# Gathered blocks added between the last chunk's shared tiles; attention rows stacked on one queue in the order of need

## The chip, the core and the metric

One core of a Trainium2 chip. The metric is device microseconds from the start to the end of one execution. All times are in microseconds (us) unless marked ns; positions such as "at 262.59" count from the start of the profiled span.

## The reference

Input x is 4 x 512 x 256 (float32). Six residual steps follow each other, each on the layer norm of x:

```
x = x + 0.5 * ffn0(norm(x));  x = x + attn0(norm(x));  x = x + 0.5 * ffn0(norm(x))
x = x + 0.5 * ffn1(norm(x));  x = x + attn1(norm(x));  x = x + 0.5 * ffn1(norm(x))
```

An ffn is a mixture of experts. A router picks 2 of 8 experts (hidden width 176) for each token; in addition a shared expert (width 352 in ffn0, 704 in ffn1) runs on all tokens. Each is silu(x Wg) * (x Wu) Wd. An attention has 16 heads of width 16 over 512 tokens in each of 4 batch entries; attn0 is causal with ALiBi, attn1 is neither and has low-rank additions to its weights. Matmuls keep float32 accuracy by splitting each operand into a high and a low half and taking three products.

## The kernel before

The six steps are six phases, named f0, a1, f2, f3, a4, f5 here, each closed by a barrier over all engines. x stays on chip as 16 blocks of 128 tokens (NB = 16), four to a chunk (TT = 4, B = 4 chunks, one for each batch entry). Each engine runs its own list of instructions in order; counters (semaphores) tie the lists together.

**An ffn phase** (`ffn_phase`). Chunks 0 to 2 run through the shared expert in tiles of 128 hidden columns: T = 3 in f0 and f2, T = 6 in f3 and f5. For a tile TensorE computes gate, up (6 matmuls of 512 columns each) and, one tile late, down (12 of 256 columns). ScalarE applies silu (L626), VectorE multiplies (`hidden`, L817), ScalarE takes the high half (L632), VectorE the low half (L823). Meanwhile tokens are sorted by expert into HBM. Then 24 pairs of sorted row tiles run through the experts, the first twelve for tokens of blocks 0 to 7, the other twelve for blocks 8 to 15, and the results are stored to `sorted_y`. While the second twelve run, blocks 0 to 7 are gathered back and added. The shared expert of chunk 3 comes last; this is called the tail. TensorE is at work there on three or six tiles, and ScalarE's first silu waits until all results are stored.

In the tail GpSimd gathers blocks 8 to 15: two indirect transfers a block (L408), into a ring of four buffers (GOT = 4). The gather of block k waits until block k - 3 counts as added (`combined`). `combine(k)` is VectorE's addition of a gathered block, two multiply-adds (L846). `add_shared(3)` adds the shared expert's output of chunk 3 (L830 in f0 and f2, one operation; L835 in f3 and f5, four). Except in f5, the tail also normalises chunk 0 for the next phase: statistics at tile 0, `normalise` behind tile 1 (L114 to L124), the low half x_lo (L143) of the two turned halves at tile 2 and at the end. VectorE's list in the tail is: the tiles, the last x_lo, blocks 8 to 11, the shared output, blocks 12 to 15.

**An attention phase** (`attention_phase`). For each batch entry b, q and k are projected, split (L1398, L1483) and rearranged by transfers inside SBUF into `stack[0]` (q) and `stack[1]` (k). The stacks have two buffers, by the parity of b. `stack_rows(eng, which, b, mt)` issues the six transfers (L1089) of one tensor and one half mt of the heads, from queue `eng`, and waits for the high and low halves first. `stack_max(m)` stacks the negated maxima of scores of head group m (four groups a batch entry) into the q rows: four small transfers (L1116). `set_rows(par)` on GpSimd clears buffer par of both stacks (L1137), each memset raising `cleared` by one, and writes rows of ones and, in a1, the ALiBi rows, for which it waits on VectorE's `alibi_lo` (L1532).

TensorE's order: projections of entry 0, turns of the normalised rows of entry 1 (L133), 12 x 2 matmuls for score maxima (L1225; VectorE takes them at L1496 in a1 and L1500 in a4), then 32 slots for each batch entry. A slot holds two score matmuls (L1238), two for the maxima of a group ahead, and the probabilities' product with v (L1259). Entry b + 1 is projected in slots 8, 10, 16 and 18 (q, k of mt 0, q, k of mt 1), its norm work is in slots 7 and 9, maxima are split in slots 5, 13, 21 and 29. Before its first maxima TensorE waits for the q and k rows of mt 0 and for the set rows; before a group's first scores it waits for that group's stacked maxima. SyncE's queue stacks q and the maxima, GpSimd's stacks k.

Of the kernel before, what the change touches and what calls it, by code (L numbers as in the profile page):

```python
# [7 lines left out]
F32 = mybir.dt.float32  # L8
# [4 lines left out]
ALU = mybir.AluOpType  # L13
# [161 lines left out]
def ffn_phase(nc, sh, name, layer, dram, out, first, last):  # L175
# [6 lines left out]
    with ExitStack() as ctx:  # L182
# [139 lines left out]
        with nc.Block() as block:  # L322
            @block.sync
            def _(sp):
# [51 lines left out]
                if last:  # L376
                    for c in range(B):
                        sp.wait_ge(combined, TT * (c + 1))
                        sp.dma_start(out[:, TT * c:TT * (c + 1)], sh.x[:, TT * c:TT * (c + 1)]).then_inc(stored, 16)
                    sp.wait_ge(stored, 16 * B)  # L380
# [322 lines left out]
            def _(dve):  # L703
# [216 lines left out]
                for t in range(T):  # L920
                    k = (B - 1) * T + t
                    if t == 0 and not last:
                        ln.stats(dve, 0, B)
                    hidden(k)
                    split_hid(k)
                    if t == 1 and not last:
                        ln.normalise(dve, 0, B)
                    if t == 2 and not last:
                        ln.split_lo(dve, sh.bank, B, 0)
                if not last:  # L930
                    ln.split_lo(dve, sh.bank, B, 1)
                for k in range(HB, HB + TT):
                    combine(k)
                add_shared(B - 1)
                dve.wait_ge(added, B)
                for k in range(HB + TT, NB):
                    combine(k)


def attention_phase(nc, sh, name, layer, dram):  # L940
# [10 lines left out]
    with ExitStack() as ctx:  # L951
# [141 lines left out]
        with nc.Block() as block:  # L1093
            @block.sync
            def _(sp):
# [23 lines left out]
                sp.wait_ge(cleared, 1)  # L1119
                stack_rows(sp, 0, 0, 0)  # L1120
                stack_rows(sp, 0, 0, 1)
                stack_max(0)
                for b in range(B):
                    for g in range(G):
                        if b < B - 1 or g + 1 < G:
                            stack_max(G * b + g + 1)
                        if b == 0 and g == 0:
                            sp.wait_ge(cleared, 3)
                        if b < B - 1 and g < KT:
                            stack_rows(sp, 0, b + 1, g)  # L1130

            @block.gpsimd
            def _(pool):
# [35 lines left out]
                for mt in range(KT):  # L1169
                    stack_rows(pool, 1, 0, mt)  # L1170
                set_rows(1)
                for b in range(B):
                    add_bo(b)
                    for g in range(G):
                        if b > 0 or g > 0:
                            make_context(G * b + g - 1)
                        if b < B - 1 and g < KT:
                            stack_rows(pool, 1, b + 1, g)
# [279 lines left out]
            def _(dve):  # L1458
# [66 lines left out]

                unit = before
# [3 lines left out]
                if causal:  # L1530
                    dve.wait_ge(alibi_hi_made, 1)
                    dve.tensor_tensor(alibi_lo[:], alibi[:], alibi_hi[:].bitcast(F32), ALU.subtract).then_inc(alibi_made, 1)  # L1532
# [221 lines left out]
```

## Time and profile before

| | |
|---|---|
| median of 3 runs | 1824.2 us (1821.38 to 1831.62) |
| profiled execution | 1827.15 us, of it span 1825.3 us |
| TensorE matmul | busy 1469.6 us (81%) |
| TensorE weight load | busy 1094.3 us (60%) |
| VectorE | busy 1014.2 us (56%) |
| ScalarE | busy 759.3 us (42%) |
| GpSimd | busy 522.5 us (29%) |
| DMA | 157.76 MB, mean 86 GB/s |
| mean granted TensorE clock | 0.878 of full |

In the rows PE is TensorE's matmul, PEld its weight load, DVE VectorE, ACT ScalarE, POOL GpSimd, SPq the DMA queue of SyncE. L12 is line 12 of the kernel. A row's bracket gives the engine's idle time ahead of the operation and what ended it. The busy shares are means over phases with different limits: a number of a whole engine says little about an edit in one place.

### The profile page before, as it was taken

The page shows a single profiled execution, that of the slowest core. Times are in us where ns is not written, and L with a number is a line of the kernel's source. Part 1 is how long each engine was busy: PE and PEld are TensorE (multiplying, and loading weights), DVE is VectorE, ACT ScalarE, POOL GpSimd, SP SyncE. Part 2 cuts the span into 40 slices and gives each one's busy share as a digit, 9 for nine tenths or more (in the row PEclk, how much of TensorE's full clock was granted, in tenths as well). Part 3 has the DMA queues.
Part 4 walks back from the last instruction along what each step waited for, and adds up shares of the span by engine and source line. Part 5 has one row for each costly group of instructions (what it writes and reads, how often), then busy time and mean ns, then how long its engine had stood idle before and what let it go on. Part 6 is the DMA issues. An engine that isn't in the chain of part 4 may idle for free. (4 is left out here: it accounts for less than half of the span.)

```text
span 1825.3 us, 27806 instructions
## 1 busy us (share of the span) xinstructions
PE 1469.6 (81%) x8620; PEld 1094.3 (60%) x8620; DVE 1014.2 (56%) x2570; ACT 759.3 (42%) x1423; POOL 522.5 (29%) x474
## 2 busy tenths in 40 slices
PE   4589964899999867996668988468989998779996
PEld 3479953444444556896657988343344334668995
DVE  4755544555554275555555645367666661665553
ACT  2334431455454333443333444115655664433441
POOL 1541336021120254132354122330211202541133
PEclk9789986789998777999788999768999998979998
DMA  5234427225220223452331352253241301322543
GB/s 178 87 101 149 153 75 123 44 29 71 34 39 2 68 92 99 136 172 71 106 113 64 122 162 93 64 71 46 27 71 19 53 2 45 121 76 67 163 144 105
DMA packets 104345, 157.76 MB, mean 86 GB/s; under 512 B 17232, under 2 KB 77920, under 8 KB 104208
## 3 DMA queue, kind: packets, MB, share of 16 engines
q1 hardware_dynamic: 85328, 109.31, 21.3%
q0 software_dynamic: 18880, 46.69, 11.3%
q8 instruction: 78, 1.28, 0.3%
q14 instruction: 59, 0.48, 0.1%
HBM read 75.59 MB, written 54.53 MB: 71 GB/s over the span
## 5 line engine op out<-in xcount | busy, mean ns | idle before, releaser
L1415 ACT ACTIVATE a_probs<-pair_b 128x512 f32<-128x512 f32 (+3 forms) x512 | 234.5, 514 | 167.9 <-PE pair_b L1245 98.6
L408 POOL DMA_INDIRECT f_arena<-sorted_y,f_y_idx x128 | 123.4, 964 | 362.0 <-issue 189.1
L1238 PE MATMUL pair_b<-a_q_stack,a_k_stack 64*128 64x512 f32 (+3 forms) x512 | 190.6, 448 | 23.2 <-DMA a_q_stack<-a_max_lo 12.7
L396 POOL DMA_INDIRECT sorted_x<-rows,f_idx x128 | 128.4, 1003 | 179.0 <-DVE f_idx L768 143.5
L1225 PE MATMUL pair_a<-a_k_stack,a_q_stack 62*128 62x512 f32 (+3 forms) x334 | 148.4, 475 | 21.7 <-DVEq L1487 12.0
L68 PE MATMUL pair_a<-f_ws_hi,f_hid_hi 128*128 128x256 f32 x288 | 91.3, 317 | 70.8 <-DVE x L835 31.4
L632 ACT ACTIVATE f_hid_hi<-f_hid 128x512 fp32r<-128x512 f32 x72 | 45.5, 632 | 226.4 <-DVE f_hid L817 226.4
L68 PE MATMUL pair_b<-f_wr_hi,f_xt_hi 128*128 x384 | 137.3, 358 | 0.0
L1259 PE MATMUL bank<-a_probs,a_v_one 128*32 128x512 f32 (+3 forms) x1024 | 127.0, 572 | 5.3 <-ACT a_heads L1422 5.3
L68 PE MATMUL pair_b<-x_hi,f_ws_hi 128*128 128x512 f32 x288 | 130.0, 451 | 0.0
L70 PE MATMUL pair_b<-f_wr_hi,f_xt_lo 128*128 x384 | 129.4, 337 | 0.0
L69 PE MATMUL pair_b<-f_wr_lo,f_xt_hi 128*128 x384 | 129.2, 337 | 0.0
L1166 POOL TENSOR_TENSOR a_context<-a_heads,a_rden 128x512 f32<-128x512 f32 x32 | 40.8, 1277 | 305.9 <-ACT a_rden L1429 305.9
L1500 DVE TENSOR_REDUCE a_neg_max<-pair_a 128x1 f32<-128x512 f32 x170 | 110.2, 680 | 30.0 <-PE pair_a L1225 28.4
L69 PE MATMUL pair_b<-x_lo,f_ws_hi 128*128 128x512 f32 x288 | 125.7, 436 | 0.0
L1225 PEld LDWEIGHTS pair_a<-a_k_stack,a_q_stack 62*128 62x128 f32 x334 | 64.2, 204 | 100.0 <-issue 44.2
L70 PE MATMUL pair_b<-x_hi,f_ws_lo 128*128 128x512 f32 x288 | 123.7, 430 | 0.0
L1238 PEld LDWEIGHTS pair_b<-a_q_stack,a_k_stack 64*128 64x128 f32 x512 | 83.8, 195 | 63.5 <-ACT a_probs L1415 40.7
L68 PE MATMUL pair_a<-f_wr_hi,f_hid_hi 88*128 x384 | 117.3, 306 | 4.3 <-ACT f_hid L685 4.3
L388 POOL TENSOR_TENSOR f_wr_lo<-f_arena,f_wr_hi 128x1216 fp32r<-128x1216 f32 x32 | 89.3, 2797 | 106.8 <-ACT f_wr_hi L605 106.7
L70 PE MATMUL pair_a<-f_wr_hi,f_hid_lo 88*128 x384 | 109.0, 284 | 0.0
L69 PE MATMUL pair_a<-f_wr_lo,f_hid_hi 88*128 x384 | 108.7, 283 | 0.0
(244 smaller groups left out, 3746.8 us busy)
## 6 DMA issues: line engine op xcount, KB each, us to landing
f_arena<-sorted_x SPq DMA_DIRECT2D x192, 128.0 KB, 2.4
sorted_y<-f_hid SPq DMA_DIRECT2D x96, 256.0 KB
f_arena<-in_routed SPq DMA_DIRECT2D x32, 608.0 KB, 3.8
sorted_x<-zero SPq DMA_DIRECT2D x64, 128.0 KB, 1.7
a_q_stack<-a_qk_hi SPq DMA_DIRECT2D x64, 128.0 KB, 4.2
a_k_stack<-a_qk_hi POOLq DMA_DIRECT2D x64, 128.0 KB, 5.5
f_arena<-in_shared SPq DMA_DIRECT2D x18, 384.0 KB, 3.8
a_q_stack<-a_qk_lo SPq DMA_DIRECT2D x32, 128.0 KB, 5.1
```

Of the source, the lines that this page charges most:

```text
L68: pe.matmul(out, w_hi, x_hi, start=start, stop=False, skip_group_check=skip)
L69: pe.matmul(out, w_hi, x_lo, start=False, stop=False, skip_group_check=skip)
L70: return pe.matmul(out, w_lo, x_hi, start=False, stop=stop, skip_group_check=skip)
L388: pool.tensor_tensor(w, raw[:, n % RING, 0:width(n)], hi.bitcast(F32), ALU.subtract).then_inc(w_split, 1)
L396: pool.indirect_dma_start(out=sh.sorted_x[k // HB], out_offset=bass.IndirectOffsetOnAxis(ap=idx[:, s, k:k + 1], axis=0), in_=sh.rows[:, c ...
L408: pool.indirect_dma_start(out=got[:, k % GOT, s], out_offset=None, in_=sh.sorted_y[h], in_offset=bass.IndirectOffsetOnAxis(ap=y_idx[:, s, ...
L632: act.activation(hid_hi[:, k % 2], hid[:, k % 2], ACT.Copy).then_inc(hid_hi_made, 1)
L1225: pe.matmul(out[:, 0:end], stack[0][rows, b % 2, 2 * g + pair, q * P:(q + 1) * P], stack[1][rows, b % 2, 2 * g + pair, 0:end], start=True, ...
L1238: ins = pe.matmul(ps_scores[n % RING][:, lo:S], stack[1][rows, b % 2, 2 * g + pair, k * P:(k + 1) * P], stack[0][rows, b % 2, 2 * g + pair ...
L1259: ins = pe.matmul(ps_o[32 * j:32 * (j + 1), lo:S], v_one[:, b % 2, k, HG * g + j], probs[:, (2 * k + j % 2) % PROBS, j // 2, lo:S], start= ...
L1415: act.activation(probs[:, u % PROBS, half, lo:S], ps_scores[n % RING][:, lo:S], ACT.Exp, scale=float(HD) ** -0.5).then_inc(b_taken, 1)
L1500: dve.tensor_reduce(out, got, AX.X, ALU.max, negate=True).then_inc(a_taken, 1)
```

## The change

Three parts. In the ffn tail the pairs of blocks (8, 9), (10, 11), ... are added behind shared tiles 1, 2, ...: one pair a tile, as far as tiles and blocks go, what is left behind the last x_lo; the shared output of chunk 3 is added last, after all 16 blocks. In f5 the store of the last chunk waits for that too.

In attention all stack rows are issued by SyncE: for entry 0 in the order q, k of mt 0, q, k of mt 1, ahead of `stack_max(0)`; for later entries k behind q, at the places where q was. SyncE waits for both memsets of a buffer, not for the first alone. GpSimd's `set_rows(1)` moves behind a wait for the first stacked maxima.

VectorE makes `alibi_lo` ahead of the four q and k splits of entry 0, not behind them.

```diff
@@ ffn_phase, SyncE @@
                         sp.wait_ge(combined, TT * (c + 1))
+                        if c == B - 1:
+                            sp.wait_ge(added, B)
                         sp.dma_start(out[...], sh.x[...]).then_inc(stored, 16)
@@ ffn_phase, VectorE, tail @@
                     if t == 2 and not last:
                         ln.split_lo(dve, sh.bank, B, 0)
+                    if t >= 1:
+                        for k in range(min(HB + 2 * (t - 1), NB), min(HB + 2 * t, NB)):
+                            combine(k)
                 if not last:
                     ln.split_lo(dve, sh.bank, B, 1)
-                for k in range(HB, HB + TT):
+                for k in range(min(HB + 2 * (T - 1), NB), NB):
                     combine(k)
+                dve.wait_ge(combined, NB)
                 add_shared(B - 1)
-                dve.wait_ge(added, B)
-                for k in range(HB + TT, NB):
-                    combine(k)
@@ attention_phase, SyncE @@
-                sp.wait_ge(cleared, 1)
-                stack_rows(sp, 0, 0, 0)
-                stack_rows(sp, 0, 0, 1)
+                sp.wait_ge(cleared, 2)
+                for mt in range(KT):
+                    for which in range(2):
+                        stack_rows(sp, which, 0, mt)
                 stack_max(0)
...
                         if b == 0 and g == 0:
-                            sp.wait_ge(cleared, 3)
+                            sp.wait_ge(cleared, 4)
                         if b < B - 1 and g < KT:
-                            stack_rows(sp, 0, b + 1, g)
+                            for which in range(2):
+                                stack_rows(sp, which, b + 1, g)
@@ attention_phase, GpSimd @@
                 set_rows(0)
-                for mt in range(KT):
-                    stack_rows(pool, 1, 0, mt)
+                pool.wait_ge(max_stacked, 64)
                 set_rows(1)
...
-                        if b < B - 1 and g < KT:
-                            stack_rows(pool, 1, b + 1, g)
@@ attention_phase, VectorE @@
+                if causal:
+                    dve.wait_ge(alibi_hi_made, 1)
+                    dve.tensor_tensor(alibi_lo[:], ...).then_inc(alibi_made, 1)
                 unit = before
                 for n in range(2 * KT):
                     split_lo(unit, 0, n)
                     unit += 1
-                if causal:
-                    dve.wait_ge(alibi_hi_made, 1)
-                    dve.tensor_tensor(alibi_lo[:], ...).then_inc(alibi_made, 1)
```

## Rows read from the trace of the kernel before

**Rows 1.** Chain that ended last, its end: start us, us, what.

```profile
1817.69 2.71 DMA f_arena<-sorted_y,f_y_idx
...
1820.94 0.48 DVE x L846
```

**Rows 2.** Timeline, VectorE, tail of f0: start, us, engine, line, operation, count [idle before].

```profile
254.29 1.59 DVE L124 TENSOR_SCALAR rows<-x,ln_mv,ln_r 128x256 f32<-128x256 f32 x4
...
264.99 1.22 DVE L830 SCALAR_TENSOR_TENSOR x<-pair_a,x 128x1024 f32<-128x1024 f32 x1
...
274.27 1.00 DVE L846 SCALAR_TENSOR_TENSOR x<-f_arena,f_wts,x 128x256 f32<-128x256 f32 x2 [1.48 <-DMA f_arena<-sorted_y,f_y_idx]
```

**Rows 3.** Timeline, GpSimd: gathers in the tails of f0, f3, f5.

```profile
262.59 0.95 POOL L408 DMA_INDIRECT f_arena<-sorted_y,f_y_idx  x1 [6.54 <-DVE x L846]
...
271.55 0.95 POOL L408 DMA_INDIRECT f_arena<-sorted_y,f_y_idx  x1 [0.30 <-issue]
...
1128.03 0.95 POOL L408 DMA_INDIRECT f_arena<-sorted_y,f_y_idx  x1 [30.80 <-DMA sorted_y<-f_hid]
...
1786.12 0.95 POOL L408 DMA_INDIRECT f_arena<-sorted_y,f_y_idx  x1 [28.70 <-DMA sorted_y<-f_hid]
```

**Rows 4.** Timeline, VectorE, tails of f3 and f5.

```profile
1148.31 0.69 DVE L817 TENSOR_TENSOR f_hid<-f_hid,pair_b 128x512 f32<-128x512 f32 x1 [2.13 <-PE pair_b L70]
...
1157.45 0.69 DVE L143 TENSOR_TENSOR x_lo<-bank,x_hi 128x512 fp32r<-128x512 f32 x1 [2.85 <-ACT x_hi L139]
...
1161.72 1.66 DVE L835 SCALAR_TENSOR_TENSOR x<-pair_a,f_gate_w,x 128x256 f32<-128x256 f32 x4
...
1171.06 1.00 DVE L846 SCALAR_TENSOR_TENSOR x<-f_arena,f_wts,x 128x256 f32<-128x256 f32 x2 [1.54 <-DMA f_arena<-sorted_y,f_y_idx]
...
1805.44 0.69 DVE L817 TENSOR_TENSOR f_hid<-f_hid,pair_b 128x512 f32<-128x512 f32 x1 [2.13 <-PE pair_b L70]
```

**Rows 5.** Timeline, TensorE: two of a shared tile's twelve down matmuls.

```profile
249.94 0.28 PE L69 MATMUL pair_a<-f_ws_lo,f_hid_hi 128*128 128x256 f32 x1
...
250.06 0.29 PE L70 MATMUL pair_a<-f_ws_hi,f_hid_lo 128*128 128x256 f32 x1
```

**Rows 6.** Timeline, SyncE's and GpSimd's queues, start of a1.

```profile
289.34 2.63 SPq L1089 DMA_DIRECT2D a_q_stack<-a_qk_hi  x4
...
298.84 2.09 POOL L1089 DMA_DIRECT2D a_k_stack<-a_qk_hi  x4
```

**Rows 7.** Stretch view: stretch, length, busy PE, PEld, DVE, ACT, POOL, clock, DMA share, GB/s.

```profile
297.00:301.00 4.00, 0.03 (x1) 0.00 (x0) 3.19 (x15) 0.50 (x2) 4.00 (x9) 1.00 1.09 131
```

**Rows 8.** Tile view of the q stack, the piece issued at 289.3 alone.

```profile
DMA to landing us min/median/max: 3.5/3.5/3.5
```

**Rows 9.** Timeline, TensorE, start of a1.

```profile
305.22 1.09 PE L133 MATMUL misc<-identity,rows 128*128 128x128 f32 x4 [1.50 <-DVE x_lo L143]
...
311.49 0.48 PE L1225 MATMUL pair_a<-a_k_stack,a_q_stack 62*128 62x128 f32 x2 [5.18 <-DMA a_k_stack<-a_qk_lo]
```

**Rows 10.** Timeline, VectorE, start of a1.

```profile
300.76 0.17 DVE L119 TENSOR_SCALAR ln_u<-ln_u 128x4 f32<-128x4 f32 x1
...
306.97 0.69 DVE L143 TENSOR_TENSOR x_lo<-misc,x_hi 128x512 fp32r<-128x512 f32 x1 [1.90 <-ACT x_hi L139]
```

**Rows 11.** Timeline, VectorE, start of a4.

```profile
1205.83 5.00 DVE L119 TENSOR_SCALAR ln_u<-ln_u 128x4 f32<-128x4 f32 x1
...
1211.07 4.05 DVE L124 TENSOR_SCALAR rows<-x,ln_mv,ln_r 128x256 f32<-128x256 f32 x4
```

**Rows 12.** Timeline, GpSimd, start of a4: first of two memsets.

```profile
1203.83 3.53 POOL L1137 MEMSET a_q_stack<- 128x4096 f32 x1
```

**Rows 13.** Timeline, SyncE's queue, slot 13 of a1's first batch entry.

```profile
356.56 0.64 SPq L1116 DMA_DIRECT2D a_q_stack<-a_max_hi  x1
```

**Rows 14.** Stretch view of two stretches of a1, columns as above.

```profile
332.00:334.00 2.00, 2.00 (x13) 0.43 (x12) 1.31 (x4) 1.00 (x3) 0.00 (x0) 0.50 0.00 0
...
355.00:356.00 1.00, 1.00 (x10) 0.46 (x12) 0.14 (x1) 1.00 (x4) 1.00 (x1) 1.00 0.47 57
```

More of the change, by code:

```diff
@@ L1524, in add_output @@
                     dve.tensor_tensor(xc, banks[unit % RING], xc, ALU.add).then_inc(a_taken, 1)
+                if causal:
+                    dve.wait_ge(alibi_hi_made, 1)
+                    dve.tensor_tensor(alibi_lo[:], alibi[:], alibi_hi[:].bitcast(F32), ALU.subtract).then_inc(alibi_made, 1)
                 unit = before
@@ L1529, in _ @@
                     unit += 1
-                if causal:
-                    dve.wait_ge(alibi_hi_made, 1)
-                    dve.tensor_tensor(alibi_lo[:], alibi[:], alibi_hi[:].bitcast(F32), ALU.subtract).then_inc(alibi_made, 1)
                 for half in range(2):
```

## The prediction

> **What bounds the kernel now.** I read the page first for the engines' shares. TensorE is busy most of the span, so only what fills or shortens a stretch in which it stands still can pay. The chain of waits, followed back from the last instruction, then says which stretches those are. It ends with a gathered block and the two multiply-adds that add it [rows 1]: the kernel's last 13 us are GpSimd's gathers and VectorE's additions, with no matmul. The timelines of VectorE and GpSimd at the ends of f0, f3 and f5 show the same tail three times, and f2 repeats that of f0. The timelines of a1 and a4 show a second kind of stretch, the start of an attention phase, in which TensorE waits for stacked rows or for the normalised rows.
>
> The phases lie one after another behind a barrier, so a microsecond off the end of any is one off the sum. Six sites count: four tails and two starts.
>
> **Tail of f0 (three shared tiles).** VectorE adds blocks 8 to 15 only after its last x_lo. Block 12's gather waits for block 8's buffer, so GpSimd stands still for 6.54 us and starts it at 262.59; the eighth issue from there starts at 271.55 [rows 3]. One issue takes 0.95 us and 0.30 of pause, 1.25 in all, two to a block. The last transfer lands 2.71 us after its issue in f5 [rows 1], and as late here: 271.55 + 2.72 = 274.27, when VectorE begins to add it. It is done at 275.27; one block costs 1.0 us of VectorE [rows 2].
>
> After the change blocks 8 and 9 follow the normalisation, which ends at 254.29 + 1.59 = 255.88 [rows 2]. Both have landed: the eighth gather of the first four blocks was over at 262.59 - 6.54 = 256.05, so block 9, four issues (5.0) ahead of it, was there by 256.05 - 5.0 + 1.8 = 252.9. Block 8 is added by 256.9, and block 12's gather starts 0.3 later, at 257.2 in place of 262.59: 5.4 earlier. What is late next? Block 14's gather needs block 10 added. VectorE ends block 9 at 257.9; then come hidden, ScalarE's high half and the low half (three times 0.7 us, by the length of the first in rows 4), x_lo (0.7), block 10 (1.0): 261.7. GpSimd itself comes to block 14 at 257.2 + 4 x 1.25 = 262.2, so it never waits. The last block lands 5.4 earlier, at 268.9, and is added by 269.9. The shared output, 1.22 us [rows 2], was in the middle and is now last: 271.1. **Gain 275.3 - 271.1 = 4.2, and the same in f2: 8.4.**
>
> The cost to TensorE: its last down product waits for hid_lo, 2 us later than before. It has nothing else to do until the tail ends, and 12 matmuls at a start-to-start of 0.12 [rows 5] are through in 1.5, near 261.4, ten microseconds ahead of the addition that needs them. Cost nothing; with that cover gone, 2 us.
>
> **Tail of f3 (six tiles).** One pair of blocks goes behind each of tiles 1 to 4. The 16 issues begin at 1128.03 [rows 3] and need 20.1 us, with 2 to 3 of gaps: the last lands near 1153. VectorE waits 2.13 us for TensorE before hidden(4) [rows 4]; a pair costs 2.0. So the pairs behind tiles 3 and 4 fit, and those behind 1 and 2 fall where TensorE waits for the normalised rows or for the product of a longer tile. After the last x_lo (1157.45 + 0.69 = 1158.14) there is only the shared output, 1.66: 1159.8. Before, the end was 1171.06 + 1.00 = 1172.06 [rows 4]. **Gain 12.3.**
>
> **Tail of f5 (six tiles, no normalisation).** Here VectorE waits for landings. The gathers start at 1786.12 [rows 3] and nothing holds them, as each buffer is freed in time: the sixteenth issue starts 15 x 1.25 later, at 1804.9, and lands 2.7 after, at 1807.6. Added by 1808.6. The wait stands ahead of hidden(5), which began at 1805.44 [rows 4] and now begins at 1808.6: TensorE's last down product and nothing else waits for that. hidden, high and low half 2.1, down 1.5 [rows 5], shared output 1.66: 1813.9. Before, the last addition ended at 1820.94 + 0.48 = 1821.4 [rows 1]. **Gain 7.5**, between 10.6 (no landing waited for: 1807.5 + 1.5 + 1.66) and 5 (each of the four pairs 0.6 later). The last store waits for two semaphores instead of one; both are up with the same instruction, cost nothing.
>
> **Start of a1.** The queues' timelines: SyncE issues the q rows from 289.34, and GpSimd the k rows only from 298.84, since the ALiBi rows ahead of them wait for VectorE [rows 6]. Meanwhile the DMA engines are full, from 297 to 301 with a share of 1.09 and 131 GB/s [rows 7], so a piece of 16 partitions x 4 x 512 floats (128 KB) takes 1.0 us. The first piece lands 3.5 us after its issue [rows 8]. TensorE is through with its turns at 305.22 + 1.09 = 306.3 but begins the score maxima at 311.49, after 5.18 us for the last k rows of the first head group [rows 9].
>
> Now six q and six k pieces of that group go first, in one queue. Issue costs SyncE 0.66 each (2.63 for four), under the 1.0 of transfer, so the transfer sets the pace: 289.34 + 3.5 + 11 x 1.0 = 303.8, with the small ALiBi rows under 305. What is late next is VectorE, whose x_lo ends at 306.97 + 0.69 = 307.66 [rows 10]; its first maximum moves there from 311.49 + 0.48 = 311.97. **Gain 4.3.** Bounds: 5.2 (the wait whole) and 0 (the landing as late as now). Moving alibi_lo ahead of the four q/k splits costs VectorE 0.7 us where it idles for ScalarE: nothing.
>
> **Start of a4.** GpSimd's memsets of the second stack buffer (3.53 us each, from 1203.83 [rows 12]) lie beside the normalisation. VectorE's 4-element tensor_scalar takes 5.00 us there and ends with the second memset; the four row operations take 4.05 [rows 11]. Undisturbed they take 0.17 [rows 10] and 1.59 [rows 2]. **Gain 4.83 + 2.46 = 7.3**, since x_lo, the turns and the maxima all hang on these rows. The stacks must keep up: 14.5 us from the first issue as in a1, where the normalisation's chain needs 307.66 - 289.34 = 18.3. They do. Bounds: 7.5 and 4.8 (only the long one recovered).
>
> **What the moved memsets meet.** They now start when the first maxima are stacked and last 7 us, with transfers and the bias addition behind them: 12 to 15 us, which I put (an estimate) within slots 0 to 6. VectorE's next tensor_scalar is in slot 9, and the second buffer is first written in slot 8, so I charge nothing. If VectorE's maxima were held as that tensor_scalar was, each phase would lose up to 7. On this the Trainium skill (SBUF — State Buffer, Who interferes with whom) says that tensor_scalar can take the port pair shared with GpSimd for a whole instruction and that tensor_reduce on trn2 can not; the 5.00 us in rows 11 agree with the first half, and no row here shows the second beside a memset. By that rule the charge is nothing as well.
>
> **The steady slots.** Six of these twelve-piece sets follow in each attention phase. SyncE issues k rows behind q rows; the stacking of the next maxima is queued behind them. In a1 that came at 356.56 [rows 13], and the DMA engines fell idle in the microsecond from 355 [rows 14]. The bytes are the same, so this stays within 0.5 us. Cost nothing; GpSimd loses 3 us of issues that nobody waited for.
>
> **The sum.** 8.4 + 12.3 + 7.5 + 4.3 + 7.3 = 39.8. The profiled execution took 1827.15 (span 1825.3), which gives 1787.35. The median of the three runs, 1824.2, lies 2.95 under it: **1784.4**. TensorE's clock, at the lower of its two levels in the first slots of a1 (0.50 in rows 14), may rise some microseconds earlier or later; I leave that in the range.
>
> **The rivals**, each on the scale of the median.
> 1. *The added blocks hold TensorE.* For: eight waits for a landing now stand ahead of a hidden(t + 1), and the cover is 2.13 against 2.0. If it fails, f3 loses 4 x 2.0 and f5 falls to 5: 39.8 - 8.0 - 2.5 = 29.3, 1794.9. Against: f3's gathers run ahead of the pairs.
> 2. *The moved memsets hold VectorE's maxima*, 7.0 twice: 39.8 - 14 = 25.8, 1798.4. For: VectorE paces the start of a4. Against: of all that VectorE does beside a memset, only tensor_scalar is seen held.
> 3. *The order of need is not kept by the queue*, so the first group lands with all 24 pieces, 289.34 + 3.5 + 23 = 315.8, later than the 311.49 of now. a1 gains nothing and loses 4.3; a4, 26.5 after its first issue, gains nothing: 39.8 - 4.3 - 7.3 - 4.3 = 23.9, 1800.3. The Trainium skill (DMA: Bandwidth & Descriptors, Issuing engines are not separate DMA queues) says that transfers of all queues interleave on the same 16 engines and that issuing from several saves only issue time. By that rule GpSimd's queue gave nothing but issue time, and SyncE's 0.66 against 1.0 does not miss it.
> 4. *Slower.* SyncE stands in k rows while the next maxima wait behind it, and scores wait for those: up to six k pieces, 6.0 us, at 12 sets: 72 - 39.8 = 32 slower, 1856. It decides from 39.8 / 12 = 3.3 us a set. Against: rows 13 and 14.
>
> **How the numbers follow.** Forecast 0.70, rival 1 0.13, rival 2 0.07, rival 3 0.05, rival 4 0.05. Some 0.5% (9 us) is what a measurement of this kernel can tell from no change. The first four all gain over 20 us; I give part of rival 4 (a set costs between 2.6 and 4) to no change: faster 0.95, same 0.02, slower 0.03. Range: below, f5 at 10.6, a1 at 5.2 and a few microseconds of clock give 1777; above, rivals 1 and 2 at 1794.9 and 1798.4, so 1799.
>
> **What would show it.** Right: f0 and f2 end with L830, f3 and f5 with L835, with no L846 behind; VectorE's last wait in f5 ahead of hidden(5) is for a landing, not for TensorE; the maxima of a1 begin behind x_lo with no wait for a DMA; L119 in a4 takes 0.2 us. Wrong: matmuls in f3's tiles that wait for hid_lo; L1500 or L1496 of several microseconds beside a memset; a first maximum in a1 that waits for a DMA; a longer wait for max_lo ahead of L1238.

## The result and the profile after

| | before | changed |
|---|---|---|
| median | 1822.8 us (4 runs, 1818.7 to 1831.6) | 1777.95 us (4 runs, 1770.3 to 1782.1) |
| profiled execution | 1827.15 us, span 1825.3 | 1770.31 us, span 1768.5 |
| mean granted clock | 0.878 | 0.892 |

The ratio, taken over all the runs, is 0.9743 (95% interval 0.9693 to 0.9793). Of 1822.8 us that is 46.8 us less, where 39.8 had been forecast; the two medians by themselves lie 44.8 apart. The median of 1777.95 lies inside the range given, 1777 to 1799, but 0.9743 of the 1822.8 is 1775.9, a microsecond under its low end. A second comparison below has 51.5. So the sign and the places were right and the size was too small; what follows is mostly about where the missing microseconds are.

Part 1 of the page, busy time of each engine in the changed kernel:

```profile
PE 1461.8 (83%) x8620; PEld 1086.7 (61%) x8620; DVE 1006.1 (57%) x2570; ACT 759.0 (43%) x1423; POOL 474.4 (27%) x378
```

The instructions of TensorE, VectorE and ScalarE are as many as before. GpSimd lost its k rows. The busy times hardly move: the gain is in stretches where engines wait.

**The end of f0.** Timeline of VectorE, then of GpSimd, changed kernel (columns as in rows 2; code lines are 2 to 5 higher than before):

```profile
253.13 1.91 DVE L848 SCALAR_TENSOR_TENSOR x<-f_arena,f_wts,x 128x256 f32<-128x256 f32 x4
254.96 0.68 DVE L819 TENSOR_TENSOR f_hid<-f_hid,pair_b 128x512 f32<-128x512 f32 x1
...
261.54 0.69 DVE L143 TENSOR_TENSOR x_lo<-bank,x_hi 128x512 fp32r<-128x512 f32 x1 [2.08 <-ACT x_hi L139]
262.14 2.83 DVE L848 SCALAR_TENSOR_TENSOR x<-f_arena,f_wts,x 128x256 f32<-128x256 f32 x6
266.19 1.00 DVE L848 SCALAR_TENSOR_TENSOR x<-f_arena,f_wts,x 128x256 f32<-128x256 f32 x2 [1.22 <-DMA f_arena<-sorted_y,f_y_idx]
267.24 1.22 DVE L832 SCALAR_TENSOR_TENSOR x<-pair_a,x 128x1024 f32<-128x1024 f32 x1
271.21 1.76 DVE L1472 MEMSET a_v_one<- 128x2048 f32 x1 [2.76 <-PEq L1624]
...
263.42 0.95 POOL L410 DMA_INDIRECT f_arena<-sorted_y,f_y_idx  x1 [0.31 <-issue]
270.72 3.51 POOL L1142 MEMSET a_q_stack<- 128x4096 f32 x1 [6.35 <-POOLq L1624]
```

As forecast: blocks 8 and 9 (x4: two operations a block) behind the normalisation, the last gather landed at 266.2, the shared output last. The last row was not in the forecast. GpSimd's first work of the next phase begins 6.35 us after its last issue has ended (264.37), and VectorE, done at 268.46, waits 2.76 for the barrier.

**The end of f3.** VectorE, then GpSimd:

```profile
1119.39 1.92 DVE L848 SCALAR_TENSOR_TENSOR x<-f_arena,f_wts,x 128x256 f32<-128x256 f32 x4
1121.61 0.69 DVE L819 TENSOR_TENSOR f_hid<-f_hid,pair_b 128x512 f32<-128x512 f32 x1 [0.30 <-PE pair_b L70]
...
1130.75 0.69 DVE L143 TENSOR_TENSOR x_lo<-bank,x_hi 128x512 fp32r<-128x512 f32 x1 [2.85 <-ACT x_hi L139]
1131.36 1.65 DVE L837 SCALAR_TENSOR_TENSOR x<-pair_a,f_gate_w,x 128x256 f32<-128x256 f32 x4
...
1134.07 3.51 POOL L1142 MEMSET a_q_stack<- 128x4096 f32 x1 [11.94 <-POOLq L1624]
```

The pair of blocks fills the wait ahead of `hidden(t + 1)`: of 2.13 us [rows 4] 0.30 is left, for TensorE. Rival 1 falls here. GpSimd has long been idle, VectorE is last, and the next phase begins 1.06 us after it.

**The end of f5.** VectorE:

```profile
1753.22 1.01 DVE L848 SCALAR_TENSOR_TENSOR x<-f_arena,f_wts,x 128x256 f32<-128x256 f32 x2 [1.39 <-DMA f_arena<-sorted_y,f_y_idx]
...
1758.09 1.00 DVE L848 SCALAR_TENSOR_TENSOR x<-f_arena,f_wts,x 128x256 f32<-128x256 f32 x2 [0.96 <-DMA f_arena<-sorted_y,f_y_idx]
1759.01 0.68 DVE L819 TENSOR_TENSOR f_hid<-f_hid,pair_b 128x512 f32<-128x512 f32 x1
...
1762.92 1.66 DVE L837 SCALAR_TENSOR_TENSOR x<-pair_a,f_gate_w,x 128x256 f32<-128x256 f32 x4 [1.85 <-PE pair_a L70]
```

The last landing stands ahead of `hidden(5)`, as the forecast said.

**The starts of a1 and a4.** SyncE's queue and VectorE in a1, then VectorE in a4:

```profile
281.10 2.65 SPq L1092 DMA_DIRECT2D a_q_stack<-a_qk_hi  x4
...
297.99 0.69 DVE L143 TENSOR_TENSOR x_lo<-misc,x_hi 128x512 fp32r<-128x512 f32 x1 [1.90 <-ACT x_hi L139]
298.59 0.28 DVE L1499 CUSTOM_DVE_ANT_0 a_masked<-pair_a,a_ahead 128x128 bf16<-128x128 f32 x1
...
1164.99 0.17 DVE L119 TENSOR_SCALAR ln_u<-ln_u 128x4 f32<-128x4 f32 x1
...
1165.39 1.38 DVE L124 TENSOR_SCALAR rows<-x,ln_mv,ln_r 128x256 f32<-128x256 f32 x4
```

In a1 the first maximum follows x_lo without a wait; the wait of 5.18 for k rows [rows 9] is gone. In a4 the 5.00 and 4.05 of rows 11 are 0.17 and 1.38. Only the 5.00 had lain beside the memsets, which ended at 1210.81. The 4.05, from 1211.07 to 1215.12, lay beside what GpSimd did behind them, its last step the addition of a bias; this row is of the kernel before:

```profile
1212.27 2.37 POOL L1159 TENSOR_TENSOR x<-x,a_bo 128x1024 f32<-128x1024 f32 x1
```

The wait that moved the memsets moved this addition as well.

**The moved memsets.** GpSimd and VectorE in a4's first slots:

```profile
1190.22 3.51 POOL L1142 MEMSET a_q_stack<- 128x4096 f32 x1 [47.63 <-DMA a_q_stack<-a_max_lo]
...
1191.48 0.69 DVE L1503 TENSOR_REDUCE a_neg_max<-pair_b 128x1 f32<-128x512 f32 x1 [3.20 <-PE pair_b L1228]
1192.09 1.28 DVE L1503 TENSOR_REDUCE a_neg_max<-pair_a 128x1 f32<-128x512 f32 x2
```

The maxima keep their 0.69 us (0.6 each where several follow each other) beside a memset of 3.51. In a1 the masked maxima do too, GpSimd and then VectorE:

```profile
316.57 3.51 POOL L1142 MEMSET a_k_stack<- 128x4096 f32 x1
...
317.66 0.69 DVE L1499 CUSTOM_DVE_ANT_0 a_masked<-pair_b,a_ahead 128x512 bf16<-128x512 f32 x1
```

Rival 2 falls.

Here are the sites in one table. A tail runs from its first gather to the last addition, a barrier from there to VectorE's first instruction of the next phase, a start from that to the first maximum. The last columns are means over all profiles of this study, of the five or six kernels with the old code at a site and the five to eight with the new (four and six for the starts), without those whose edit touches the site.

| site | before | changed | gain | forecast | mean old | mean new | gain |
|---|---|---|---|---|---|---|---|
| f0 tail | 28.94 | 24.79 | 4.2 | 4.2 | 29.96 | 24.74 | 5.2 |
| f2 tail | 29.00 | 24.84 | 4.2 | 4.2 | 29.56 | 24.77 | 4.8 |
| f3 tail | 44.03 | 31.71 | 12.3 | 12.3 | 44.22 | 31.40 | 12.8 |
| f5 tail | 35.30 | 29.08 | 6.2 | 7.5 | 35.43 | 29.72 | 5.7 |
| barriers f0, f2, f3 | 13.30 | 8.38 | 4.9 | 0 | 13.27 | 8.32 | 4.9 |
| a1 start | 32.63 | 27.38 | 5.2 | 4.3 | 32.67 | 27.46 | 5.2 |
| a4 start | 44.11 | 37.25 | 6.9 | 7.3 | 44.42 | 37.05 | 7.4 |
| sum | | | 43.9 | 39.8 | | | 46.0 |

### The profile page after: what moved, and what is told of

The parts are those of the page before. It is cut to its first block and busy times, and to the rows that moved or that the text cites. A ratio compares the mean times of both kernels' runs of the same rounds, so it can differ in the third digit from the quotient of the medians.

```text
span 1768.5 us, 27807 instructions
## 1 busy us (share of the span) xinstructions
PE 1461.8 (83%) x8620; PEld 1086.7 (61%) x8620; DVE 1006.1 (57%) x2570; ACT 759.0 (43%) x1423; POOL 474.4 (27%) x378
## 5 line engine op out<-in xcount | busy, mean ns | idle before, releaser
L1241 PE MATMUL pair_b<-a_q_stack,a_k_stack 64*128 64x512 f32 (+3 forms) x512 | 190.4, 447 | 23.5 <-DMA a_q_stack<-a_max_lo 12.7
L1503 DVE TENSOR_REDUCE a_neg_max<-pair_a 128x1 f32<-128x512 f32 x170 | 110.2, 680 | 27.2 <-PE pair_a L1228 26.4
L68 PEld LDWEIGHTS pair_a<-f_ws_hi,f_hid_hi 128*128 128x128 f32 x288 | 60.8, 211 | 83.8 <-issue 54.9
```

What stands on the lines that cost most here:

```text
L68: pe.matmul(out, w_hi, x_hi, start=start, stop=False, skip_group_check=skip)
L1241: ins = pe.matmul(ps_scores[n % RING][:, lo:S], stack[1][rows, b % 2, 2 * g + pair, k * P:(k + 1) * P], stack[0][rows, b % 2, 2 * g + pair ...
L1503: dve.tensor_reduce(out, got, AX.X, ALU.max, negate=True).then_inc(a_taken, 1)
```

## The experiments

### The two halves apart

e1_tail is the kernel before with the ffn part of the change; e2_attn is the kernel before with the attention parts.

```diff
+                    if t >= 1:
+                        for k in range(min(HB + 2 * (t - 1), NB), min(HB + 2 * t, NB)):
+                            combine(k)
...
-                for k in range(HB + TT, NB):
-                    combine(k)
```

> The ffn tails of the change alone (and the store's second wait); attention as before. Theory (the gains add up by site): from the first gather of the tail to the next phase's first instruction f0 and f2 lose 5.4 each, f3 14.8, f5 6.2 to its last addition, as in the changed kernel: 31.8 us, a ratio near 0.983. a1 and a4 keep 44.1 us and 32.6 us from the start of the phase's first VectorE memset to the first maximum. Rival (what is left of the measured gain is a better clock that the shorter pauses bring): the stretches between, whose code is untouched, are shorter too, and the ratio is under 0.978.

> The attention part of the change alone; ffn tails as before. Theory (sites add up): a1's first maximum comes 5.3 us sooner and a4's 6.9 us sooner after the phase's first VectorE memset, nothing else moves: 12 us, ratio near 0.9935. Rival (steady slots pay too, since GpSimd issues no transfers there): the stretch from the first maximum to the end of a1 or a4 shrinks by 2 us or more, as it did in a4 in the one profile of the changed kernel (317.5 to 315.1), and the ratio is near 0.991.

e1_tail: 1794.05 us against 1826.5, ratio 0.9833 (0.9793 to 0.9872), 30.5 us. e2_attn: 1809.65, 0.9907 (0.9872 to 0.9943), 17.0 us. The product is 0.9742, the ratio of the whole change, so the halves add up within these intervals. In e1_tail the tails are 24.5, 24.7, 31.7 and 30.2 and the starts as before (32.7, 44.7); in e2_attn it is the other way round (tails 29.0, 28.9, 44.0, 35.5; starts 26.8, 37.3). Each effect sits where its edit is. The 17.0 us of e2_attn are more than the theory's 12 and near its rival's figure, but the rival's reason does not hold. The stretch from a4's first maximum to the end of the phase was indeed 315.1 us in place of 317.5, yet it was also 314.7 to 315.0 in e1_tail, e3_alibi and e4_memset, where GpSimd still issues the k rows, and a1's stretch grew from 307.7 to 309.9. The two starts gave 12.7 of the 17.0; the interval of the ratio, 10.4 to 23.4 us, holds both figures.

### The ALiBi half alone

```diff
+                if causal:
+                    dve.wait_ge(alibi_hi_made, 1)
+                    dve.tensor_tensor(alibi_lo[:], ...).then_inc(alibi_made, 1)
                 unit = before
```

> The kernel before with alibi_lo ahead of the four q and k splits, nothing else. Theory (the queue's order of need is what pays in a1): GpSimd issues its k rows from about 292.7 in place of 298.8, but they share the DMA engines with q of mt 1, so the first group's 12 pieces land among 18: about 309.8, a gain of 1.5 to 2.5 us in a1. Rival (the ALiBi wait alone was the cause): the first maximum comes right behind x_lo, 4.3 us sooner, with no wait for a DMA. a4 stays as before with either.

Both missed: a1's start was 38.0 us, 5.4 longer than before. GpSimd and VectorE in that kernel:

```profile
297.25 3.53 POOL L1137 MEMSET a_q_stack<- 128x4096 f32 x1
300.70 3.53 POOL L1137 MEMSET a_k_stack<- 128x4096 f32 x1
...
296.39 7.99 DVE L1537 CAST a_mask<-a_mask_in 128x256 bf16<-128x256 f32 x1
...
307.56 4.17 DVE L124 TENSOR_SCALAR rows<-x,ln_mv,ln_r 128x256 f32<-128x256 f32 x4
```

The k rows were out early, so the memsets behind them slid to 297.25 and lay over a VectorE cast. The cast ended only with the second memset, 7.99 us for work that took 0.30 in the kernel before. (It began at 296.39, while GpSimd issued its last k rows, and 0.9 ahead of the first memset; what held it up to there the rows do not separate.) The four row operations behind it took 4.17 beside the bias addition, which ran from 308.90 to 311.25. In the kernel before, the wait for `alibi_lo` had kept the memsets behind the normalisation of a1 by luck. So the early ALiBi half needs the late memsets. The Trainium skill (SBUF — State Buffer, Who interferes with whom) lists copy, cast and tensor_scalar as operations that can contend with GpSimd for a shared port pair, one of the two fully blocked meanwhile, and tensor_reduce as one that never does on trn2. The 7.99 of the cast and the 0.69 of L1503 above agree with it.

### The memsets alone

```diff
                 for mt in range(KT):
                     stack_rows(pool, 1, 0, mt)
+                pool.wait_ge(max_stacked, 64)
                 set_rows(1)
```

> The kernel before with the second buffer's memsets behind the first stacked maxima, k rows still issued by GpSimd. Theory (two bounds lie close behind each other in a4): VectorE's tensor_scalar takes 0.17 us and the row operations 1.4, so the normalised rows come 7.3 us sooner, but the k rows of mt 0, which share the DMA engines with q of mt 1, land only some 17 to 20 pieces after the first issue, and the first maximum waits 3 to 5 us for a DMA: a gain of 2.5 to 4.5. Rival (the memsets were the only bound): a gain of 7 us with no wait for a DMA. a1 stays as before with either; no VectorE maximum grows longer beside the memset.

The theory missed and its rival came true: a4's start fell to 36.95 us, all that the change gains there, with the k rows still in GpSimd's queue and no wait for a transfer ahead of the first maximum. a1's stayed at 32.54. Of the attention part this one wait makes a4's 7 us by itself.

### The k rows in GpSimd's queue again

The changed kernel, with `stack_rows(pool, 1, ...)` back in GpSimd's list.

```diff
                 set_rows(0)
+                for mt in range(KT):
+                    stack_rows(pool, 1, 0, mt)
                 pool.wait_ge(max_stacked, 64)
```

> The changed kernel with one part undone: GpSimd's queue issues the k rows again, as before the change; the ALiBi low half stays early and the memsets of the second buffer stay behind the first stacked maxima. In the changed kernel a1 goes from its first VectorE instruction to its first score maximum in 27.4 us, a4 in 37.3. Theory (what paid was the early ALiBi half and the late memsets; the queue itself gives nothing, as two queues share the same engines): a1 27.4 and a4 37.3 again, each within 0.5, no wait for a transfer ahead of the first maxima, the sum unmoved. Rival A (one queue in the order of need pays by itself, since q and k pieces that interleave land together and late): the twelve pieces needed first land among up to 24, so a1's first maximum comes 2 to 5 us later behind a wait for a k row, a4's up to 1 later. Rival B (two queues are better, as SyncE's issues set the pace): a1 unmoved, but the steady slots 1 to 3 us shorter.

1775.3 us. The starts were 28.1 and 37.8, where the changed kernel had 27.4 and 37.2. That is a little beyond the 0.5 allowed, but e10_pool_late below, with these parts unedited, had 28.2 and 37.7. In a1 the first maximum stood right behind x_lo, so rival A's 2 to 5 us are not seen there. In a4 something of it is. TensorE, then VectorE:

```profile
1173.04 0.76 PE L1229 MATMUL pair_a<-a_k_stack,a_q_stack 62*128 62x512 f32 x1 [1.20 <-issue]
...
1173.83 0.69 DVE L1504 TENSOR_REDUCE a_neg_max<-pair_a 128x1 f32<-128x512 f32 x1 [0.65 <-PE pair_b L1229]
```

In the changed kernel these matmuls follow the turns at once; here they start 1.20 us late and the first maximum stands 0.65 behind x_lo. The profile names no releaser; a late k row would look so, as TensorE's wait for one in the next experiment bears the same mark, but it is not shown. Rival B fails: from the first maxima on the two phases took 308.0 and 317.0 us, 307.8 and 315.1 in the changed kernel, so nothing was shorter. Two queues did meet: four q pieces took SyncE 5.36 us to issue beside GpSimd's, 2.7 alone.

```profile
282.20 5.36 SPq L1092 DMA_DIRECT2D a_q_stack<-a_qk_hi  x4
```

So what pays in a1 is the early ALiBi half made harmless by the late memsets; the move of the queue gives nothing that shows there, and at most 0.65 us in a4. The Trainium skill (DMA: Bandwidth & Descriptors, Issuing engines are not separate DMA queues) states that transfers issued by different engines run on the same 16 DMA engines and interleave, and that issuing from several saves only the time of initiating them. The start of a1 in this run, no shorter with two queues, agrees.

### The order of need undone

```diff
-                for mt in range(KT):
-                    for which in range(2):
+                for which in range(2):
+                    for mt in range(KT):
                         stack_rows(sp, which, 0, mt)
```

> The changed kernel with SyncE's order for entry 0 turned to q of both halves, then k of both halves; nothing else. The six k pieces needed first then stand behind 18 pieces in place of 12. In the changed kernel the first piece is issued at 281.1 and the first maximum follows x_lo at 298.6 with no wait for a transfer. Theory (the queue is served in order at 1.0 us a piece, and the order is worth its pieces): the 18th piece lands 281.1 + 3.5 + 17 = 301.6, so the first maximum comes 3 us later, behind a wait for a k row; a4, whose norm chain is longer, is unmoved. Rival (pieces move faster than 1.0 us where nothing else moves, or the norm chain covers it): both unmoved, within 0.5.

The first maximum, VectorE in a1:

```profile
297.53 0.69 DVE L143 TENSOR_TENSOR x_lo<-misc,x_hi 128x512 fp32r<-128x512 f32 x1 [1.90 <-ACT x_hi L139]
301.77 0.29 DVE L1499 CUSTOM_DVE_ANT_0 a_masked<-pair_a,a_ahead 128x128 bf16<-128x128 f32 x1 [3.55 <-PE pair_a L1228]
```

The q rows were first issued at 280.7: 3.5 + 17 x 1.0 gives 301.2, and TensorE began at 301.3. A piece a microsecond, served in order, is right. That a4 would be unmoved was wrong: its start was 41.9 us, 4.6 longer. Its normalisation is no longer than a1's once the memsets are gone (x_lo done 17.7 us after the first issue), so 18 pieces are too late there as well. Within one queue the order is worth 3.6 and 4.6 us.

### Who is last at the barrier

Two kernels lay a spare instruction behind the last one of an engine in each ffn phase: e9 a VectorE memset behind the last addition, e10 a GpSimd memset behind the last gather.

```diff
                 add_shared(B - 1)
+                dve.memset(spare[:], 0.0)
...
                     gather(h)
+                pool.memset(spare[:], 0.0)
```

> The changed kernel with a spare VectorE memset of 128 x 1024 floats, of 0.5 to 1.1 us, behind the last addition of every ffn phase. It asks who is last at the barrier behind the tail. Theory (in f0 and f2 GpSimd, which is ready for the next phase only 6.3 us after its last gather is issued; in f3 VectorE): from the last addition to the next phase's first VectorE instruction f0 stays at 2.75 and f2 at 4.08, each within 0.15, while f3 goes from 1.55 to 1.55 plus the memset. Rival (VectorE is last everywhere): all three grow by the memset's length.

> The changed kernel with a spare GpSimd memset of 128 x 2048 floats, 1.8 us by the 3.53 us of one of twice the size, behind the last gather of every ffn phase. Theory (GpSimd bounds the end of f0 and f2 with work of its own, 6.3 us in a row behind its last gather): from the last addition to the next phase's first instruction f0 goes from 2.75 to 4.5 and f2 from 4.1 to 5.9; f3, where GpSimd had been idle for 12 us, stays at 1.55. Rival A (the 6.3 us are a wait for the landing of its last gather, 2.7 us, or for another engine, so that the memset lies inside): f0 and f2 stay. Rival B (VectorE is last everywhere): all three stay; it differs from A by the run with the spare VectorE memset.

| barrier behind | changed | e9, VectorE + 0.91 | e10, GpSimd + 1.82 |
|---|---|---|---|
| f0 | 2.75 | 2.73 | 4.62 |
| f2 | 4.08 | 3.97 | 5.83 |
| f3 | 1.55 | 2.62 | 1.55 |

Both came out as the theory had it (in f3 the spare memset began 0.16 us behind the last addition: 0.16 + 0.91 is the 1.07 by which that barrier grew). GpSimd in e10, the end of f0:

```profile
264.07 1.82 POOL L425 MEMSET f_spare<- 128x2048 f32 x1
272.23 3.51 POOL L1144 MEMSET a_q_stack<- 128x4096 f32 x1 [6.34 <-POOLq L1626]
```

In f0 and f2 it is GpSimd that sets when the next phase begins. In f0 its next work comes 6.34 us behind whatever it did last, a gather or a memset, so the wait is not for a landing. f3 begins with no work for GpSimd that would show this; there VectorE's first instruction came 8.1 us behind GpSimd's last gather issue, in the kernel before and in the changed one alike, and the spare memset moved it. What GpSimd does in these microseconds the profile does not show. Against the 1.55 behind f3, where VectorE is last, VectorE had 1.2 us to spare in f0, just what the shared output cost.

### The changed kernel, and the one before, again

> The changed kernel once more, unedited, timed in more rounds. The two profiled executions differed by 43.9 us at the places that the change touches (26.9 in the tails, 4.9 at the barriers behind them, 12.1 at the starts of the attention phases), while stretches with the same instructions differed by up to 5 each way. Theory (the sites are the whole effect): the medians differ by 43.9, a ratio of 0.9759, with an interval that holds it. Rival (the first comparison's 46.8 is right and 3 us more are gained outside the sites): 0.9743, and stretches outside that are shorter than those of before in every profile of the changed kernel.

1775.5 us (5 runs) against 1827.9 (11 runs): 0.9718 (0.9696 to 0.9739), 51.5 us, interval 47.7 to 55.6. Theory and rival both missed: 43.9 lies outside the interval, and so does the rival's ratio of 0.9743. Nor was the rival's sign there, stretches outside the sites that are shorter in every profile: their sum was 1562.0, where kernels with old tails had 1559.0 to 1570.2. So the kernel before was profiled again:

> The kernel before once more, unedited, for a second profile of it. Up to here the stretches whose instructions no kernel of the study changes add up to 1570.2 us in the one profile of before, 1559.0, 1566.6 and 1564.3 in the three kernels with the old tails, and to between 1557.6 and 1563.2 in the eight with the new ones. f3 from its start to its last gathers took 248.3 to 253.2 behind an old tail of f2, and 245.1 to 248.5 behind a new one. Theory (how often TensorE's clock is granted at the lower level differs from execution to execution, whatever the tails): a sum anywhere from 1558 to 1570 and f3's stretch anywhere from 245 to 253. Rival (the old tails make the stretches behind them longer): a sum of 1564 or more and f3's stretch at 248.3 or more.

The sum was 1566.1 and f3's stretch 247.5. Both lie in the theory's ranges; of the rival's two bounds the sum meets one and f3's stretch misses the other. But its tail of f0 was 1.3 us longer than in the first profile, and that explains something. VectorE in f0's tail, then the stretch view of its last shared tile in the first profile and in this one (columns as in rows 7):

```profile
259.07 0.69 DVE L143 TENSOR_TENSOR x_lo<-bank,x_hi 128x512 fp32r<-128x512 f32 x1 [3.62 <-ACT x_hi L139]
```

```profile
256.33:260.33 4.00, 3.72 (x31) 3.37 (x29) 1.44 (x3) 1.36 (x3) 0.00 (x0) 1.00 0.12 33
```

```profile
253.35:257.35 4.00, 4.00 (x24) 4.00 (x23) 1.41 (x3) 1.11 (x2) 0.00 (x0) 0.61 0.11 33
```

The tile ran at the full granted clock (2.4 GHz) in the one and mostly at the lower level (1.2 GHz) in the other; the last x_lo waited 3.62 us for its rows in place of 2.25, and in the old order the additions, the gathers that wait for them and the end of the phase all came 1.3 later. Over the study the old tails of f0 and f2 measured 28.9 to 29.0 where the clock over the four microseconds from 6 to 2 ahead of that x_lo was 1.00, 30.2 to 30.3 where it was 0.57 to 0.63, and 31.3 to 31.4 where it was 0.50. The new ones measured 24.5 to 24.9 at either level, in f0 of the changed kernel's first profile with the clock at 0.50 from 256 to 260: the gathers no longer hang on x_lo.

### The old tail in f2 alone

```diff
-                    if t >= 1:
+                    if t >= 1 and name != "f2":
```

Behind the loop f2 keeps the old order, the other phases the new one.

> The changed kernel with the old tail in f2 alone; the tails of f0, f3 and f5 are the new ones. It gives the size of that one tail with its barrier (28.9 in the changed kernel, 34.2 in the one before: 5.3 longer), and asks whether f3's stretch behind it, with the same instructions in all kernels, hangs on it. Theory (it does not): f3's stretch between 245 and 248.5, as in the eight profiles with a new f2 tail. Rival (it does): 248.3 or more, 3.4 above the mean of the eight, 246.6, with a lower granted clock.

1785.7 us. f2's tail and barrier were 34.1, 5.1 longer. f3's stretch behind it, of the same instructions in all kernels, was 249.7 at a clock of 0.90: outside the theory's range and within the rival's. Its rows here and in the changed kernel:

```profile
865.86:1115.56 249.70, 217.00 (x1358) 202.14 (x1359) 140.93 (x369) 102.86 (x178) 81.47 (x63) 0.90 0.35 114
```

```profile
855.62:1101.30 245.68, 213.56 (x1360) 197.40 (x1361) 141.16 (x369) 102.82 (x178) 82.18 (x62) 0.91 0.36 116
```

Behind an old tail of f2 this stretch took 247.5 to 253.2 (six profiles, mean 249.6), behind the changed kernel's tail 245.1 to 248.5 (seven, 246.8). That points to a link through the clock, with overlap. But this kernel's sum outside the sites, 1568.2, is higher than four of the five with all tails old, so chance moves these stretches by as much. A link of some 2.8 us is likely and not shown.

### A better version

From the table and the barrier: in the three-tile tails block 8 is added ahead of the normalisation; in the six-tile tails one block fewer goes behind tile 1 and one goes behind tile 5.

```diff
+                    if t == 1 and T == 3:
+                        combine(HB)
                     if t == 1 and not last:
                         ln.normalise(dve, 0, B)
...
-                        for k in range(min(HB + 2 * (t - 1), NB), min(HB + 2 * t, NB)):
+                        late = 1 if T > 3 else 0
+                        for k in range(HB + (1 if t == 1 and T == 3 else max(2 * (t - 1) - late, 0)), min(HB + 2 * t - late, NB)):
```

> A version meant to be better than the changed kernel. In the three-tile tails block 8 is added ahead of the normalisation, not behind it, so that the gather of block 12 finds its buffer free (GpSimd stands 1.0 us for it in the changed kernel). In the six-tile tails one block fewer goes behind tile 1 and one goes behind tile 5, so that the last landing (at 1758.1 in the changed kernel) stands behind hidden(5), not ahead of it. Theory: GpSimd is done 0.7 us earlier in f0 and f2 and the next phase begins as much earlier (GpSimd is last at that barrier): tail and barrier together 27.5 becomes 26.8 and 28.9 becomes 28.2; f3 within 1 us of 31.7; in f5 hidden(5) starts 2 us earlier and the tail goes from 29.1 to 27.4. Together 3 us, a ratio of 0.998 to the changed kernel. Rival: the added block delays the normalisation by 1.0 us, the rows' turns and x_lo with it, and VectorE becomes last: f0 and f2 gain nothing or lose up to 1; in f3 the block behind tile 5 stands ahead of x_lo and costs 1.

1769.97 us (6 runs) against 1775.5 for the changed kernel on the same chip, ratio to before 0.9686 (0.966 to 0.9713). Tails: f0 23.95 and f2 23.98 (0.8 less each, barriers unmoved, so GpSimd was indeed the last), f3 30.2, f5 26.0, where 27.4 was expected. The 1.5 of f3 are not clear of chance: with its old code in e5_pool_k and e11_after that tail was 30.6 too. VectorE's end of f5:

```profile
1759.08 0.69 DVE L825 TENSOR_TENSOR f_hid_lo<-f_hid,f_hid_hi 128x512 fp32r<-128x512 f32 x1 [0.70 <-ACT f_hid_hi L634]
1759.69 1.00 DVE L848 SCALAR_TENSOR_TENSOR x<-f_arena,f_wts,x 128x256 f32<-128x256 f32 x2
1761.63 1.66 DVE L837 SCALAR_TENSOR_TENSOR x<-pair_a,f_gate_w,x 128x256 f32<-128x256 f32 x4 [0.94 <-PE pair_a L70]
```

The last block is added while TensorE runs the last down product. The tails give about 6 us, where 3 had been expected, and the medians 5.5; the intervals of the two ratios overlap (0.9696 to 0.9739, and 0.966 to 0.9713), so the order of the two kernels rests on the rows more than on the times.

## Why the prediction was too small

- **Tails of f0 and f2, 4.2 each.** Measured 4.2 each in the profiles compared. The step that failed is the one ahead of the sum, "a microsecond off the end of any is one off the sum", with the end of the phase read at VectorE. The end of VectorE's list is not the end of the phase. GpSimd, done with its gathers 5.4 us earlier as worked out, is the last at the barrier, and the 1.22 us charged for the shared output at the end lie in its shadow. 1.3 and 1.2 more.
- **Tail of f3, 12.3.** Measured 12.3. The barrier behind it, held constant in the sum, fell from 4.0 to 1.55: before, GpSimd's 6.3 us ended last there too (its row below), and now VectorE does. 2.4 more. The three barriers, 4.9 us, which the sum held constant, are most of the 7.0 between 39.8 and 46.8.

```profile
1175.55 3.51 POOL L1137 MEMSET a_q_stack<- 128x4096 f32 x1 [6.32 <-POOLq L1621]
```

- **Tail of f5, 7.5.** Measured 6.2, mean 5.7. The order of events was as said. The sixteen issues took 19.85 us from first to last where 15 x 1.25 = 18.8 had been put, since four took 1.1 to 1.4 in place of 0.95. That is 1.1 of the 1.3 missing; the rest lies behind the last landing, 6.5 us to the end where 6.3 had been put. Over all profiles the miss is 1.8.
- **Start of a1, 4.3.** Measured 5.2. The wait vanished as said, and its cover, x_lo, came itself 0.9 earlier: in the projections the granted clock was 0.93 over the second five microseconds, where it was 0.76 before (rows below). That is no work of the change: in the second profile of the kernel before the clock was 1.00 there and x_lo came earlier still, 27.1 us into the phase where it was 28.3 in the first and 27.5 in the changed kernel. The old start hung on the k rows, the new one hangs on x_lo. The cause named was half wrong: neither the queue nor its order made the gain by itself (the runs of the ALiBi half and of GpSimd's k rows), though a bad order within SyncE's queue loses it.
- **Start of a4, 7.3.** Measured 6.9, mean 7.4, and the run with the memsets alone has it all. The size was right, but 2.5 of it were put down to the memsets and belong to the steps behind them, the bias addition among them, which the same wait moved.
- **Moved memsets, steady slots, charged nothing.** Maxima beside memsets keep their time; a1's slots took 307.8 us, 307.7 before. Rival 4, whose price was 72 us over both phases, falls. Smaller differences hang on the clock. Over all profiles a1's slots took 307 to 309 us with the k rows in GpSimd's queue (six) and 308 to 312 with them in SyncE's (eight). The changed kernel shows nearly all of that by itself: its second profile kept within 0.1 us of the first for 270 us of a1's slots and then lost 3.0, at a granted clock of 0.63 over the last 41 us, against 0.75. Whether the change makes the slower end more frequent stays open.
- **The base.** The sum stood on one profile of before in which f0's and f2's last tiles ran at the full clock. Over five or six profiles the old tails are 1.0 and 0.6 longer. Rows of an old tail whose chain goes through matmuls give its gain at the clock of that execution only.
- **The range.** Its low end allowed "a few microseconds of clock". Stretches that no kernel changed spread over 12 us between executions. With the means of the sites, 46.0, and 4.9 between the mean sums outside them (1565.2 with old tails, 1560.4 with new ones), 50.9 are accounted for of 51.5. Of these 4.9, how much is chance stays open.

Two rows give the clock in a1's projections, before and changed:

```profile
289.30:294.30 5.00, 5.00 (x20) 4.02 (x19) 2.22 (x3) 1.48 (x3) 0.00 (x0) 0.76 0.72 122
```

```profile
281.20:286.20 5.00, 5.00 (x26) 4.25 (x26) 2.35 (x4) 2.07 (x3) 1.22 (x3) 0.93 0.76 137
```

## What to carry to other kernels

Where a phase ends in a barrier, follow every engine to its first instruction of the next phase, not only the one whose work ends last: a change that frees two engines gains at the barrier as well, and work moved into the shadow of a third is free. When a wait is removed, look at what was queued behind it; the wait may have been holding a memset away from VectorE. And price a stretch that runs through matmuls from more than one execution, for its clock may differ.

## What the runs showed of the hardware

- GpSimd's first work of the next phase came 6.3 us after the end of its last instruction, a gather or a memset, behind f0 and (before the change) behind f3. Behind the changed f3, where VectorE was last, it came 1.1 us after VectorE's last addition.
- A VectorE cast of 0.30 us took 7.99 beside two GpSimd memsets of 3.53; four row operations of 1.38 together took 4.05 and 4.17 beside its bias addition of 2.4; masked and plain maxima beside memsets took their usual 0.69.
- The same instructions of f3 took 245.1 to 253.2 us, at a mean granted clock of 0.91 to 0.88. The old tails of f0 and f2 took 28.9, 30.3 or 31.4 us by the clock of one tile.
- Four issues of 128 KB pieces took SyncE 5.4 us while GpSimd issued as well, 2.7 alone.
